# Adaptive-norm attention block: queries of pairs 2 to 15 as row products in three fp32r terms with h stationary, turned by transposes

**Profiler page.** The page is one execution under the profiler, slowest core; times in us unless marked ns, Lnnn a source line. Parts: engine busy times, 40 slices in busy tenths (PEclk is TensorE's granted clock), DMA queues, the critical chain, the costliest instruction groups (busy, mean ns, idle before and its releaser), DMA issues.

```text
span 210.1 us, 4096 instructions; the slowest of 8 cores (206.2 to 210.1 us)
## 1 busy us (share of the span) xinstructions
PE 203.3 (97%) x1334; PEld 183.2 (87%) x1334; DVE 159.9 (76%) x414; ACT 134.4 (64%) x316; POOL 0.9 (0%) x8
## 2 busy tenths in 40 slices
PE   6995999999999999999999999999999999999994
PEld 6995999999999999998788887888888888886974
DVE  1784667657686866899678987898897997986794
ACT  5033444545544445666698988988989989879440
POOL 1000000000000000000000000000000000000000
PEclk9998899999999999999999999999999999999999
DMA  5999399767899999929788789959968823323001
GB/s 108 303 286 331 131 283 338 240 211 205 236 168 231 335 331 247 350 97 255 245 184 239 169 116 356 297 165 318 255 127 220 308 71 89 103 54 115 34 0 50
DMA packets 17588, 43.08 MB, mean 205 GB/s; under 512 B 2208, under 2 KB 2720, under 8 KB 16928
## 3 DMA queue, kind: packets, MB, share of 16 engines
q1 hardware_dynamic: 15552, 36.00, 61.1%
q10 hardware_dynamic: 2016, 6.82, 9.5%
HBM read 42.55 MB, written 0.26 MB: 204 GB/s over the span
## 4 chain that ended last, share of the span: by engine, by line
PE 89%; DMA 6%; SPq 2%; DVE 1%; issue 0%; DVEq 0%
PE bank L950 21%; PE bank L880 21%; PE bank L875 14%; PE bank L994 9%; PE bank L984 7%; PE bank L966 7%; DMA w_raw<-wq 6%; PE bank L974 3%; PE bank L1019 1%; PE bank L1086 1%; PE bank L1000 1%; SPq L242 1%; PE bank L1036 1%; SPq L281 1%; PE bank L901 1%; PE bank L1080 1%
## 5 line engine op out<-in xcount | busy, mean ns | idle before, releaser
L950 PE MATMUL bank<-w_hi,hcat 128*128 128x512 f32 x128 | 45.5, 436 | 0.0
L880 PE MATMUL bank<-hcat,w_hi 128*128 128x256 f32 x240 | 44.9, 288 | 0.0
L880 PEld LDWEIGHTS bank<-hcat,w_hi 128*128 128x128 f32 x240 | 37.2, 191 | 0.0
L875 PE MATMUL bank<-h,w_raw 128*128 128x128 f32 x256 | 32.7, 282 | 2.4 <-DMA w_raw<-wq 2.4
L880 PE MATMUL bank<-hcat,w_lo 128*128 128x256 f32 x120 | 33.9, 283 | 0.0
L875 PEld LDWEIGHTS bank<-h,w_raw 128*128 128x128 f32 x256 | 31.3, 198 | 2.6 <-DMA w_raw<-wq 2.5
L372 ACT ACTIVATE work<-kT 128x512 f32<-128x512 f32 x15 | 9.5, 631 | 30.3 <-DVE kT L608 30.3
L950 PEld LDWEIGHTS bank<-w_hi,hcat 128*128 128x128 f32 x128 | 23.9, 189 | 4.9 <-DVE v L714 0.4
L616 DVE TENSOR_SCALAR qT<-bank,vec,gain 128x128 f32<-128x128 f32 x32 | 11.7, 406 | 18.0 <-ACT work L365 16.1
L950 PE MATMUL bank<-w_lo,hcat 128*128 128x512 f32 x64 | 25.3, 395 | 0.0
L880 PEld LDWEIGHTS bank<-hcat,w_lo 128*128 128x128 f32 x120 | 22.9, 191 | 0.0
(11 more groups left out here) (146 smaller groups left out, 338.1 us busy)
## 6 DMA issues: line engine op xcount, KB each, us to landing
wv_raw<-wv SPq DMA_DIRECT2D x32, 256.0 KB, 7.7
wo_raw<-wo SPq DMA_DIRECT2D x32, 256.0 KB, 4.1
w_raw<-wq ACTq DMA_DIRECT2D x13, 512.0 KB, 7.6
w_raw<-wk SPq DMA_DIRECT2D x12, 512.0 KB, 6.2
w_raw<-wmod_late SPq DMA_DIRECT2D x4, 1024.0 KB, 7.8
w_raw<-wk SPq DMA_DIRECT2D x8, 256.0 KB, 11.2
w_raw<-wq SPq DMA_DIRECT2D x3, 512.0 KB, 13.3
wv_raw<-wmod_early SPq DMA_DIRECT2D x4, 256.0 KB, 7.8
```

What stands on the lines that cost most here:

```text
L875: return mm(q_place(n), raw_pair[:, SLOT["q", n // 2], n % 2, k, :], h[:, k, 0:OWN], start=k == 0, stop=k == KT - 1)
L880: last = mm(k_place(n), lhs[:, s, n % 2, k, :], hcat[:, k, rhs], start=k == 0 and i == 0, stop=k == KT - 1 and i == 2)
L950: last = mm(v_bank[t][:, :], hcat[:, k, lhs], rhs[:, s], start=k == 0 and i == 0, stop=k == KT - 1 and i == 2)
```

**Timings so far.**

| | before |
|---|---|
| time, median of 3 (lowest, highest) | 210.12 us (209.57, 210.42) |
| the profiled execution: its time, span of its slowest core | 211.91 us, 210.1 us |
| TensorE, VectorE, ScalarE busy, share of the span | 97%, 76%, 64% |
| busy of 10 us, from 45 to 55 us: TensorE, VectorE, ScalarE | 10.00, 7.41, 4.41 us |
| DMA share in the same 10 us | 0.73 |
| TensorE waits that the trace puts down to another engine or a transfer | 2.4 us on a query load, 1.7 us on the identity |

**Task.**

```python
h = layernorm(x) * (1 + ca) + sa
q, k, v = h @ Wq + bq, h @ Wk + bk, h @ Wv + bv      # 512 -> 4096, 32 heads of 128
q, k = rms_norm(q, gq), rms_norm(k, gk)              # over all 4096 columns
attn = softmax(q @ k.T / sqrt(128)) @ v              # by head
x = x + ga * (attn @ Wo + bo)
h = layernorm(x) * (1 + cb) + sb
x = x + gb * (h @ W.T + bias + lora(h))
```

**Modification.** Pairs 0 and 1 keep the direct query product. For the others, two pairs form a group of four heads: the query weights are split into a high and a low part on ScalarE and VectorE (`q_split`), TensorE multiplies them as the moving operand (512 columns) with h stationary, which gives 128 tokens by 512 query columns; ScalarE copies this from PSUM, four transposes turn it back, ScalarE squares it and applies gain and bias. In each group the two key pairs now precede the queries; the second-last and last key pairs enclose the last query group. Behind the last keys come three value chunks, then the sums of squares, then one chunk.

```diff
+DIRECT_Q = (0, 1)
+GROUPS = range(1, NG)
...
+        with nc.sbuf_tensor("q_split", [P, 2, 2, KT, HPG * HD], F32R) as q_split:
...
-        k_bank, q_bank = bank[0:BANKS], bank[4:8]
+        k_bank, row_bank, column_bank = bank[0:BANKS], bank[7], bank[5]
+        Q_BANK = {0: bank[4], 1: bank[6]}
...
         def q_place(n):
-            j = n % 2
-            return q_bank[j if n < 2 else (n // 2 + 1) % BANKS][:, j * OWN:(j + 1) * OWN]
+            p, j = divmod(n, 2)
+            if p not in DIRECT_Q:
+                return column_bank[:, n % HPG * OWN:(n % HPG + 1) * OWN]
+            return (bank[5] if n == 1 else Q_BANK[p])[:, j * OWN:(j + 1) * OWN]
+
+        def wq_part(p, part):
+            g, j = divmod(p, 2)
+            return q_split[:, g % 2, part, :, j * 2 * HD:(j + 1) * 2 * HD].rearrange("p k (j n) -> p j k n", j=2)
...
         # ScalarE
...
+            def hi_q(p):
+                act.wait_ge(raw_in[SLOT["q", p]], LANDED["q", p])
+                after(act, q_rows_mm, p // 2 - 2)
+                nc.scalar.activation(wq_part(p, 0), raw_pair[:, SLOT["q", p]], ACT.Copy).then_inc(wq_hi, 1)
+
+            def copy_rows(g):
+                act.wait_ge(q_rows_mm, g)
+                nc.scalar.activation(q_rows, row_bank[:, :], ACT.Copy).then_inc(q_rows_copied, 1)
+
+            def gain_turned(g):
+                act.wait_ge(gain_ready, 2)
+                for n in range(g * HPG, (g + 1) * HPG):
+                    nc.scalar.activation(qT[:, n], q_place(n), ACT.Identity, scale=gain[:, n:n + 1],
+                                         bias=gain_bias[:, n:n + 1]).then_inc(q_grouped, 1)
...
+            for g in GROUPS[:-1]:
+                a, b = 2 * g, 2 * g + 1
+                if g == 1:
+                    square_q(1)
+                    hi_head(6)
+                    hi_head(7)
+                    load_queries(4)
+                else:
+                    copy_rows(g - 1)
+                hi_q(a)
+                hi_w(a + 2)
+                hi_q(b)
+                square_k(a)
+                load_queries(a + 3)
+                if g > 1:
+                    square_q(a - 2)
+                    square_q(b - 2)
+                    gain_turned(g - 1)
+                if b + 2 < PAIRS - 1:
+                    hi_w(b + 2)
+                if b + 3 < PAIRS:
+                    load_queries(b + 3)
+                square_k(b)
+            hi_q(PAIRS - 2)
+            copy_rows(NG - 2)
+            hi_q(PAIRS - 1)
+            hi_w(PAIRS - 1)
+            square_k(PAIRS - 2)
+            square_q(PAIRS - 4)
+            square_q(PAIRS - 3)
+            gain_turned(NG - 2)
+            copy_rows(NG - 1)
+            hi_wv(0)
+            hi_wv(1)
+            square_q(PAIRS - 2)
             square_q(PAIRS - 1)
+            hi_wv(2)
+            hi_wv(3)
+            square_k(PAIRS - 1)
+            hi_wv(4)
+            gain_turned(NG - 1)
...
         # VectorE
...
+            def lo_q(p):
+                dve.wait_ge(wq_hi, p - 1)
+                nc.vector.tensor_tensor(wq_part(p, 1), raw_pair[:, SLOT["q", p]], wq_part(p, 0).bitcast(F32), ALU.subtract).then_inc(wq_lo, 1)
...
-            for p in range(2, PAIRS - 1):
-                gain_q(p - 1)
-                add_k(p - 1)
-                if ("k", p + 1) in BY_HEAD:
-                    lo_head(2 * p + 2)
-                    lo_head(2 * p + 3)
+            for g in GROUPS[:-1]:
+                a, b = 2 * g, 2 * g + 1
+                if g == 1:
+                    lo_head(6)
+                    lo_head(7)
+                    gain_q(1)
                 else:
-                    lo_w(p + 1)
-                bias_k(p)
-                if p % 2 == 0 and p > 2:
-                    add_q(p // 2 - 1)
+                    lo_w(b)
+                add_k(a - 1)
+                lo_q(a)
+                bias_k(a)
+                lo_q(b)
+                lo_w(a + 2)
+                bias_k(b)
+                add_k(a)
+                if g > 1:
+                    add_q(g - 1)
+            lo_q(PAIRS - 2)
+            lo_q(PAIRS - 1)
+            bias_k(PAIRS - 2)
+            add_k(PAIRS - 3)
+            lo_w(PAIRS - 1)
+            add_k(PAIRS - 2)
+            add_q(NG - 2)
+            dve.wait_ge(q_summed, NG - 2)
+            nc.vector.tensor_tensor(acc_q[:, 0:S], acc_q[:, 0:S], acc_q[:, S:], ALU.add).then_inc(q_summed, 1)
             lo_wv(0)
             lo_wv(1)
-            gain_q(PAIRS - 2)
-            add_k(PAIRS - 2)
-            dve.wait_ge(q_summed, NG - 2)
-            nc.vector.tensor_tensor(acc_q[:, 0:S], acc_q[:, 0:S], acc_q[:, S:], ALU.add).then_inc(q_summed, 1)
+
             def add_last_q(half):
                 dve.wait_ge(q_squared, H - 2 + 2 * half)
                 dve.wait_ge(q_summed, NG - 1 + half)
@@ -665,21 +749,20 @@
                 nc.vector.tensor_tensor(acc_q[:, 0:S], acc_q[:, 0:S], last_q, ALU.add).then_inc(q_summed, 1)
 
             add_last_q(0)
+            lo_wv(2)
             bias_k(PAIRS - 1)
-            lo_wv(2)
+            lo_wv(3)
...
         # TensorE
+            def query_rows(g):
+                pe.wait_ge(wq_lo, 2 * g)
+                after(pe, q_rows_copied, g - 1)
+                for k in range(KT):
+                    for i, (lhs, part) in enumerate(((0, 0), (S, 0), (0, 1))):
+                        last = mm(row_bank[:, :], hcat[:, k, lhs:lhs + OWN], q_split[:, g % 2, part, k, :],
+                                  start=k == 0 and i == 0, stop=k == KT - 1 and i == 2)
+                last.then_inc(q_rows_mm, 1)
+
+            def turn_rows(g):
+                pe.wait_ge(q_rows_copied, g)
+                pe.wait_ge(q_ready, 2)
+                after(pe, q_grouped, HPG * (g - 1))
+                for n in range(g * HPG, (g + 1) * HPG):
+                    last = nc.tensor.transpose(q_place(n), q_rows[:, n % HPG * HD:(n % HPG + 1) * HD], ident[:])
+                last.then_inc(q_turned, 1)
+
             def query_pair(p):
                 pe.wait_ge(raw_in[SLOT["q", p]], LANDED["q", p])
-                after(pe, q_ready, max(2 * (p - BANKS) + 2, 2) if p >= BANKS - 1 else 0)
                 for n in (2 * p, 2 * p + 1):
                     for k in range(KT):
                         last = queries(n, k)
                 last.then_inc(q_mm, 1)
 
+            def key_head(n):
+                pe.wait_ge(w_lo_done, n - 1)
+                for k in range(KT):
+                    last = keys(n, k)
+                return last
+
             def key_pair(p):
                 after(pe, k_ready, max(2 * (p - BANKS) + 2, 2) if p >= BANKS - 1 else 0)
-                for n in (2 * p, 2 * p + 1):
-                    pe.wait_ge(w_lo_done, n - 1)
-                    for k in range(KT):
-                        last = keys(n, k)
-                last.then_inc(k_mm, 1)
+                key_head(2 * p)
+                if p == PAIRS - 1:
+                    turn_rows(NG - 1)
+                key_head(2 * p + 1).then_inc(k_mm, 1)
 
             pe.wait_ge(h_lo, KT)
-            for p in range(1, PAIRS):
-                key_pair(p)
-                query_pair(p)
+            key_pair(1)
+            query_pair(1)
+            for g in GROUPS[:-1]:
+                key_pair(2 * g)
+                if g > 1:
+                    turn_rows(g - 1)
+                key_pair(2 * g + 1)
+                query_rows(g)
+            key_pair(PAIRS - 2)
+            turn_rows(NG - 2)
+            query_rows(NG - 1)
+            key_pair(PAIRS - 1)
...
-            pe.wait_ge(q_ready, H - 2)
-            for c in range(2):
+            pe.wait_ge(q_ready, 4)
+            for c in range(3):
                 pe.wait_ge(wv_lo, c + 1)
                 values_of(c, 0)
             pe.wait_ge(k_ready, H)
             mm(rk_bank[:, 0:S], ones[:], acc_k[:, 0:S], start=True, stop=True).then_inc(rk_mm, 1)
             pe.wait_ge(q_summed, NG + 2)
             mm(rms_bank[:, 0:P], acc_q[:, 0:OWN], ones[:], start=True, stop=True).then_inc(rms_mm, 1)
-            for c in range(2, KT):
-                pe.wait_ge(wv_lo, c + 1)
-                last = values_of(c, 0)
-            last.then_inc(v_first_mm, 1)
+            pe.wait_ge(wv_lo, KT)
+            values_of(KT - 1, 0).then_inc(v_first_mm, 1)
             scores(0)
             scores(1)
             values_of(0, 1).then_inc(v_mm, 1)
```

More of the change, by code:

```diff
@@ L87, in adaln_block @@
         qT = sb("qT", [P, H, OWN])
+        with nc.sbuf_tensor("q_split", [P, 2, 2, KT, HPG * HD], F32R) as q_split:
+            pass
         v = sb("v", [P, NG, TT, GW])
@@ L107, in adaln_block @@
         gain = sb("gain", [P, H])
+        gain_bias = sb("gain_bias", [P, H])
         c_sb = sb("c_sb", [P, KT])
@@ L142, in adaln_block @@
         rk_step = early[:, 0:S]
+        q_rows = early[:, 0:D]
         mod_acc = early[:, :].rearrange("p (m d) -> p m d", m=4)
@@ L188, in adaln_block @@
```

(87 more changed lines are left out.)

**Effect.** New time over old: 1.0445, so slower.

| | before | changed |
|---|---|---|
| executions compared | 209.45 to 211.04 us | 218.97 and 219.87 us |
| ratio to before, 95% interval | | 1.0445 [1.0386, 1.0504] |
| profiled execution: its time, span of its slowest core | 211.91 us, 210.1 us | 218.97 us, 217.2 us (core 6) |
| TensorE, VectorE, ScalarE busy | 97%, 76%, 64% | 94%, 77%, 74% |

The changed kernel is 4.5% slower, about 9.4 us; forecast were 209.8 us and at most 212.4. Executions in which two or more cores ran at a clock of 0.82 to 0.87 are left out of every comparison here, and so is one of the changed kernel at 222.79 us with all cores at 0.975 to 0.984, which leaves few of some kernels.

The account below looks back on a forecast made before the run. The prediction took TensorE to bound the changed stretch; -1.5 us from the groups, +1.1 behind the last keys and +0.4 for the first group summed to about nothing, put slightly lower at 209.8 us, range 208.0 to 212.4.

Parts of the forecast that it names:

- They fit, barely: ScalarE some 7.8, VectorE some 8 of 9.1 us per group; second split ends about 1 us early, no steady stall.
- the sum of -1.5 + 1.1 + 0.4: Whole change: group gain, TensorE idle behind the last keys and first-group cost in us, together about nothing.
- The way to slower that was named: Two nearly full engines wait for each other's split halves: TensorE loses 0.4 us per group, giving 212.5 us; slower 0.33.
- The gain in the groups: Steady groups on TensorE: 9.32 us falls to about 9.1 to 9.2, 0.15 to 0.3 less; seven give 1 to 2 us.
- switches between kinds of matmul: TensorE in each new group: changing between kinds of matmul costs an estimated 0.2 us.
- The last keys put last: Last keys to sum of squares: three chunks fill 2.1 of 3.17 us, so TensorE idles about 1.1 us.
- The first group: First query group: its queries must be split before the row product, adding 0.4 us.

**Why the prediction was wrong.**

**The main cause.** The forecast was 209.8 us (208.0 to 212.4), and the kernel takes about 219.4 us, 4.5% more than the kernel before. Most of the loss comes from the load of the last query weights (pair 15, 512 KB). Before, TensorE read them directly, last of all: asked for at 79.7 us, used at 91.6, a lead of 11.9 us for a load that took 8.9 us. Changed, ScalarE wants them for its split at 83.4 (core 6), 5.8 us after they are asked for, and the load still takes 7.9 to 9.8 us, because value, projection and row prefetches of 2.25 MB are on their way beside it. TensorE stands still for 1.8 to 3.7 us ahead of the last row product (the 512-column query product of a group of four heads), and on six of eight cores its clock then falls to half for some microseconds. With nothing changed but these prefetches made to wait, the load lands in 3.8 to 5.1 us, the wait on the last row product goes, and the changed kernel takes 213.1 us in one execution. With the first group's splits also put earlier, which was no gain in time, it takes 211.97 us, 1.1% above the kernel before.

**The step that failed** is "They fit, barely; in the order written the second split of a group ends about 1 us before TensorE wants it. I expect no steady stall", and with it the sum of -1.5 + 1.1 + 0.4. The first part was right: VectorE is busy for 8.3 to 8.9 and ScalarE for 8.0 to 9.0 of 10 us from 35 to 75 us on core 0, and TensorE has no wait in the steady groups. (ScalarE and VectorE come to 7.7 and 7.8 us of each 8.93 us group on core 0; 7.8 and 8 were forecast.) In the steady groups the second split ends 1.2 us before its use (68.98 and 70.21 on core 0). But in the last group it ends 3.2 us after TensorE is ready on core 6. The sum has a term for engines only and none for the loads that feed the splits. A split moves the first use of weights ahead of the product, and the last row product has one key pair ahead of it where the others have two. The steady groups were also only just right: with the prefetches held back, the load of pair 11 came so late on four of eight cores that the fifth row product waited 0.4 to 1.7 us. From the trace of the kernel before, the lead (issue to first use) and the landing time could have been set side by side.

**The way to slower that was named** was the coupling of two nearly full engines at 0.4 us in each of seven groups. It did not come in the changed kernel: 8.93 us per group is the pace of the matmuls alone.

**The gain in the groups** was put at 0.15 to 0.3 us each, with 0.2 us for switches between kinds of matmul. The terms as written do not give that: 3.40 us go and 2.77, 0.43 and 0.2 us come, which is nothing gained. It is 0.39 us: twelve row matmuls take 2.75 us (70.21 to 72.96 on core 0) and four transposes 0.36 us, 0.29 us less than the queries. The rest is in the switches, which cost about 0.06 us in a new group where they cost 0.16 us in an old one. Seven groups give 2.7 us instead of 1 to 2.

**The last keys put last** were priced at 1.1 us of idle TensorE. The wait is 1.5 to 1.6 us. By the trace the key bias stands behind a value chunk's split on VectorE, and another such split stands between it and the addition of the squares; no run put the bias first. And the chunk that was moved ahead of the sum shortens nothing behind it: from the sum to the loop's transposes both kernels take 9.1 us, with one chunk (0.69 us) less to do, so the chain that starts at the sum sets the loop's start. With the two late loads and also the last key pair's squares left out the kernel took 0.9 us less than with the loads alone left out, in one execution of each.

**The first group** was priced at 0.4 us. Its row product waits 1.3 to 3.4 us on the eight cores; on core 6, where it waits 2.1 us, the load of pair 3 arrives 7.3 us after its issue. With this load and that of pair 15 left out, 0.9 to 1.5 us of wait remain. By the trace VectorE then works without a gap up to the end of pair 3's split (26.93 to 32.34 on core 4) and the row product starts at 32.39, so VectorE sets that part. With this split put ahead of the key bias, the wait was 0.4 to 0.9 us on five cores where it had been 1.5 to 1.6 us on five, but the kernel's time did not show it.

**The clock** had no term in the forecast. On core 6, the slowest, it cost 4.1 us: from the first row product to the transposes behind it 7.30 us passed where core 0 took 5.77, and from the last row product to the sum of squares 12.57 us where core 0 took 10.03. When idle matmuls filled both waits, the clock stayed at 1.00 in the profiled execution and the kernel took 217.75 us, 4.0% above the kernel before where the changed kernel is 4.5% above it, with intervals that overlap. The idle work was in places longer than the wait, so the clock's share of the 9.4 us lies somewhere between nothing that the times can show and 4 us; the standing still is the greater part.

On core 0, whose clock stayed at 1.00, the sum closes to 0.3 us over the stretch from the first split keys to the sum of squares. Its matmuls are 2.0 us less than before (seven groups of 0.39 us less, one value chunk of 0.69 us more). Its idle times, read from start to start, come to 7.2 us (0.8 us at the keys of pair 2, 2.7 us at the first row product, 2.0 us at the last, 1.7 us at the sum). That makes 5.2 us, and the stretch grew by 5.5 us, from 71.4 to 76.9. On core 6 the same four idle times are 0.5, 2.3, 3.5 and 1.7 us; with the 4.1 us of the clock and the 2.0 us won they make 10.1 us of the 10.4 by which the stretch grew from 71.4 to 81.7 us. What is still open: why 2.5 us are left with the prefetches held back has been split by traces only (waits of 1.6 us at the sum, 0.4 to 4.0 us in all at the first and fifth row products, less 2.0 us won), not by a kernel that ends all of them.

**What to carry to other kernels.**

When an operand gets a preparation step (a split here), its first use moves ahead and its transfer has a shorter lead, so for every load in the stretch write down issue, landing and first use, old and new. Look at the last and the first round of a loop by themselves: the steady rounds here won 0.39 us each, 2.7 us in all, and on core 0 the waits took back 7.2 us, most of it at the two ends. A round that just holds can tip with the next change, as the fifth one did on some cores. Prefetches for a later stage that were issued in the same microseconds as the last load of this one doubled that load's landing time here; holding them back is one line.

**What the runs showed of the hardware.**

- TensorE's granted clock fell to 0.50 (1.2 of 2.4 GHz) after it had stood still for 2.1 us at one place and 3.2 us at another on core 6, and stayed at 1.00 on core 0 after waits of 2.6 and 1.8 us at the same two places. Core 7 stood still for 3.2 us at the last and kept a mean of 0.998, so the length of the wait alone does not tell. In the kernel with held prefetches it fell to 0.50 on core 1 behind a wait of 1.6 us ahead of the sum of squares, and stayed at 1.00 on six cores behind the same wait. With the two row-product waits filled by matmuls it read 0.999 or 1.000 on all eight cores of the profiled execution. At half clock twelve row matmuls took 5.49 us, at full clock 2.91 us.
- One load of 512 KB landed in 7.9 to 9.8 us beside 2.25 MB of loads issued around it from another queue, and in 3.8 to 5.1 us with these held back.
- Going from the three-term matmuls of 512 columns to those of 256 and back cost next to nothing: a group takes 8.93 us, which is 48 matmuls at 0.12 us, 12 at 0.23 us and four transposes in 0.36 us, to within 0.1 us.
